# Splits moved at the start of a fused attention and feed-forward kernel, and its last activations and PSUM banks reordered

**Profiler page.** How to read it: one execution, slowest core, us unless ns; L and a number is a source line. 1 busy time by engine, 2 the same in 40 slices (tenths; PEclk the granted TensorE clock), 3 DMA queues, 4 the chain that set the end, 5 groups by cost and what they waited for, 6 DMA issues and landing times.

```text
span 1977.5 us, 33604 instructions
## 1 busy us (share of the span) xinstructions
PE 1950.2 (99%) x11232; PEld 1860.2 (94%) x11232; DVE 1603.4 (81%) x2994; ACT 1007.4 (51%) x2338; POOL 1140.7 (58%) x1273
## 2 busy tenths in 40 slices
PE   8999999999999999999999999989999999999999
PEld 7899899999999999999999999989999999999998
DVE  7877887788877787877787887888888888888875
ACT  5565565555555555555555553344444444444442
POOL 6756665523435332444333335798888888887871
PEclk9999999999999999999999999999999999999999
DMA  6435434332332323333323324211111110111101
GB/s 205 139 97 177 153 122 135 127 109 89 125 117 92 129 92 111 112 119 103 108 90 109 124 77 131 66 33 33 40 36 33 33 33 33 33 33 33 33 1 67
DMA packets 93514, 174.54 MB, mean 88 GB/s; under 512 B 13264, under 2 KB 49760, under 8 KB 91296
## 3 DMA queue, kind: packets, MB, share of 16 engines
q1 hardware_dynamic: 93344, 172.39, 26.7%
HBM read 139.00 MB, written 33.36 MB: 87 GB/s over the span
## 4 chain that ended last, share of the span: by engine, by line
PE 89%; DVE 6%; issue 1%; ACT 1%; POOL 1%; DMA 0%; SPq 0%; DVEq 0%; ACTq 0%; POOLq 0%
PE psum L425 44%; PE psum L801 20%; PE psum L456 6%; PE psum L489 4%; PE psum L497 4%; PE psum L512 3%; PE psum L518 3%; PE psum L513 3%; PE psum L575 1%; DVE ysum L1482 1%; PE psum L528 1%; DVE tT_lo L1219 1%; DVE g L1449 0%; DVE g L1444 0%; ACT g L1025 0%
## 5 line engine op out<-in xcount | busy, mean ns | idle before, releaser
L909 ACT ACTIVATE work<-psum,stats,q_rstd 100x361 f32<-100x361 f32 x256 | 163.6, 650 | 169.3 <-DVE stats L1320 169.2
L1219 DVE TENSOR_TENSOR kaT_lo<-psum,kaT_hi 128x488 fp32r<-128x488 f32 (+2 forms) x384 | 213.8, 612 | 38.9 <-ACT kaT_hi L849 38.9
L425 PE MATMUL psum<-wk,ctxT_hi 128*122 128x512 f32 x768 | 240.9, 395 | 0.0
L1909 POOL TENSOR_TENSOR inter_lo<-g,inter_hi 128x400 fp32r<-128x400 f32 x128 | 143.5, 1126 | 125.6 <-ACT inter_hi L849 124.7
L849 ACT CAST kaT_hi<-psum 128x488 fp32r<-128x488 f32 (+2 forms) x384 | 178.8, 540 | 51.4 <-PE psum L497 50.7
L1753 POOL TENSOR_TENSOR k_ss<-k_ss,power 122x4 f32<-122x4 f32 x192 | 193.8, 1009 | 16.0
L1751 POOL TENSOR_SCALAR k_ss<-k_ss 122x4 f32<-122x4 f32 x192 | 37.0, 193 | 269.6 <-DVE k_ss L1275 269.6
L1310 DVE TENSOR_REDUCE stats<-psum 100x2 f32<-100x722 f32 x128 | 115.7, 904 | 80.1 <-PE psum L456 80.1
L425 PE MATMUL psum<-inter_hi,down_hi 128*128 128x400 f32 x512 | 176.7, 345 | 3.6 <-POOL inter_lo L1909 2.4
L425 PE MATMUL psum<-inter_lo,down_hi 128*128 128x400 f32 x512 | 176.2, 344 | 0.0
L425 PE MATMUL psum<-inter_hi,down_lo 128*128 128x400 f32 x512 | 175.9, 344 | 0.0
(11 more groups left out here) (267 smaller groups left out, 6156.2 us busy)
## 6 DMA issues: line engine op xcount, KB each, us to landing
head_w<-spill_sq SPq DMA_DIRECT2D x48, 512.0 KB, 3.5
head_w<-spill_so SPq DMA_DIRECT2D x46, 512.0 KB, 3.8
wk<-spill_sk SPq DMA_DIRECT2D x12, 1024.0 KB, 4.8
wv<-spill_sv SPq DMA_DIRECT2D x48, 256.0 KB, 2.8
spill_so<-head_w SPq DMA_DIRECT2D x16, 512.0 KB, 3.0
spill_sq<-head_w SPq DMA_DIRECT2D x14, 512.0 KB, 3.0
wk_raw<-in_ctxT SPq DMA_DIRECT2D x12, 361.0 KB, 3.9
spill_sk<-wk SPq DMA_DIRECT2D x4, 1024.0 KB, 6.2
```

The source lines that it names most:

```text
L425: last = e.matmul(out, a_, b_, start=begins and i == 0, stop=ends and i == len(passes) - 1)
L909: e.activation(attn[h][:, 0:SKV], bank[3 + h][0:SQ, 0:SKV], ACT.Exp, bias=st[:, h:h + 1], scale=rq[:, i * QH + h:i * QH + h + 1], accum_ou ...
L1219: e.tensor_tensor(dst, src, high.bitcast(F32), ALU.subtract).then_inc(S[sem], 1)
L1909: e.tensor_tensor(il[:, :], gact[n % 3][:, :], ih[:, :].bitcast(F32), ALU.subtract).then_inc(S["il"], 1)
```

**Starting point.**

- Median of 3 runs: 1980.84 us (1976.94 to 1981.91)
- Profiled execution: its time: 1979.3 us
- Profiled execution: span: 1977.5 us
- TensorE (PE) busy: 1950.2 us, 99%
- VectorE (DVE) busy: 1603.4 us, 81%
- GpSimd (POOL) busy: 1140.7 us, 58%
- ScalarE (ACT) busy: 1007.4 us, 51%
- PE idle in 15 to 20 us, granted clock there: 2.85 us, 0.80
- PE idle in 20 to 25 us, granted clock there: 0.00 us, 0.86
- PE idle in 50 to 60 us: 2.28 us
- PE idle in 60 to 100 us: 1.63 us

**Reference program.**

```python
x = x + xattn(layernorm(x), ctx_1024)        # x (16, 100, 512), ctx (16, 361, 256)
x = x + ffn(layernorm(x))

# xattn: 16 heads of 128
q, k, v = h @ Wq, ctx @ Wk, ctx @ Wv         # Wq (512, 2048), Wk and Wv (256, 2048)
q, k = rmsnorm(q, gq), rmsnorm(k, gk)        # per head
out = softmax(q k^T / sqrt(128)) v @ Wo      # Wo (2048, 512)

# ffn: 4-bit codes with a scale per 32 inputs, dequantised to float32
gate, up = x @ Wg^T, x @ Wu^T                # 512 -> 4096
out = (gelu_tanh(gate) * up) @ Wd^T          # 4096 -> 512
```

**Modification.** Four things. In the prologue GpSimd waits for the fourth normalisation (`xn1` at 4) before it makes the low parts of the first two head weights. In the first units the split of the value weights 0 and 1 (and the load and store that go with it) moves from unit 0 to unit 2, two sums of key squares in unit 0 are taken ahead of the transposed attention, and the third query of quad 1 is multiplied in two parts in unit 2, its eviction and squares moving to unit 3. At the end VectorE gates activation n-2 before it makes the argument of n-1, splits n-2 itself instead of GpSimd, and makes its last three held additions after the last activation. The last eleven down products take four PSUM banks in turn instead of two.

```diff
@@ -53,6 +53,7 @@
             ("c", "S4", "B22"), ("a", "A22", "T4"))
 NP = len(PRODUCTS)
 HELD = 3
+TAIL = 4 * STEPS - 8 + 8 * PAIRS - HELD
 WARM = 28
 GELU_C = 0.7978845608028654
 GELU_A = 0.044715
@@ -148,7 +149,7 @@
     quad, i = u // GB, u % GB
     if quad >= NQUAD:
         return []
-    return [4 * quad, 4 * quad + 1] if i == 0 else [4 * quad + 2, 4 * quad + 3] if i == GB - 1 else []
+    return [4 * quad, 4 * quad + 1] if u in (2, GB, 2 * GB, 3 * GB) else [4 * quad + 2, 4 * quad + 3] if i == GB - 1 else []
 
 
 def norm2_at(u):
@@ -405,6 +406,9 @@
             return raw_more if (h, r) == (1, 0) else raw
 
         def down_bank(q):
+            if q >= TAIL:
+                r = (q - TAIL) % 4
+                return role_bank(r, PAIRS - 1, "b") if r < 2 else bank[4 + r][:, 0:CT]
             return bank[4 + q % 4 if q < 4 * STEPS - 4 else 6 + q % 2][:, 0:CT]
 
         def row_half(tile, z):
@@ -677,7 +681,7 @@
                     query(1, 1, 7, (0, 1))
                 elif u == 2:
                     query_evicted(1, 1)
-                    query(1, 2, 7)
+                    query(1, 2, 7, (0, 1))
                 if i == 0 and quad > 0:
                     e.wait_ge(S["oTl"], 4 * (quad - 1) + 1)
                     value_of(quad - 1, 2, 7)
@@ -717,7 +721,7 @@
                     elif i in (1, 2):
                         e.wait_ge(S["x1"], 4 * (quad - 1) + i)
                     norm_transposed(norm2_at(u - 1), 2, 6)
-                if u < 2:
+                if u < 3:
                     query(1, i, 7, (2, 3))
                 elif i == 0 and more:
                     e.wait_ge(S["oTl"], 4 * (quad - 1) + 3)
@@ -762,7 +766,9 @@
                 if q < 4:
                     e.wait_ge(S["x3l"], c + 1)
                 else:
-                    e.wait_ge(S["yadd"], q - 3 if q < 4 * STEPS - 4 else q - 1)
+                    e.wait_ge(S["yadd"], q - 3 if q < 4 * STEPS - 4 or q > TAIL + 3 else q - 1 if q < TAIL else TAIL)
+                if TAIL <= q < TAIL + 2:
+                    e.wait_ge(S["inter"], block_index(PAIRS - 1, 0) + 1)
                 wh, wl = (t[:, :].rearrange("p (z n) -> p z n", z=2) for t in weight[2][jt % 2])
                 matmul3(down_bank(q), [(wh[:, z, cols(c, P)], wl[:, z, cols(c, P)], activated(parts[z])[0][:, :], activated(parts[z])[1][:, :])
                                        for z in range(2)]).then_inc(S["down"], 1)
@@ -1039,7 +1045,7 @@
             for u in range(UNITS - 1):
                 quad, i = u // GB, u % GB
                 more = quad + 1 < NQ
-                if i in (1, 2) and more:
+                if i in (1, 2) and more or u == 3:
                     query(quad + 1, i - 1, 7)
                 for h in range(QH):
                     exponential(u, h)
@@ -1060,7 +1066,8 @@
                         e.wait_ge(S["d_wk"], 16 * (quad + 2))
                         e.wait_ge(S["d_ks"], 16 * (quad + 1))
                         hi(wk[0], wk_raw[:, :, :], "wkh")
-                    query(quad + 1, i, 7)
+                    if u != 2:
+                        query(quad + 1, i, 7)
                 if u == UNITS - 4:
                     split_x(0)
                 elif u == UNITS - 2:
@@ -1526,8 +1533,8 @@
                     inverse(u, h, h)
                     normalise_attn(u, h)
                 key_sums(u + 1, 0)
+                key_sums(u + 1, 1)
                 if u > 0:
-                    key_sums(u + 1, 1)
                     key_sums(u + 1, 2)
                 if g + 1 < NG and v in (10, 11):
                     ln1_moments(coming + 2 * (v - 10))
@@ -1536,7 +1543,6 @@
                     value_lo(quad - 1, 1, 6)
                 transposed_attn(u)
                 if u == 0:
-                    key_sums(1, 1)
                     key_sums(1, 2)
                 normalise_keys(u + 1, 0)
                 normalise_keys(u + 1, 1)
@@ -1545,7 +1551,7 @@
                     value_lo(quad - 1, 3, 6)
                 elif i in (1, 2) and quad > 0:
                     add_output(quad - 1, i - 1 if more else 2 * i - 1, 6)
-                if i >= 2 and more:
+                if i >= 2 and more and u != 2:
                     query_lo(quad + 1, i, 7)
                 attended(u, 0)
                 normalise_keys(u + 1, 2)
@@ -1729,14 +1735,15 @@
             n = block_index(PAIRS, 0)
             q = 4 * STEPS - 8 + 8 * PAIRS
             gelu(n - 2)
+            gated(n - 2)
             argument(n - 1)
-            gated(n - 2)
-            down_add(q - 3)
+            e.wait_ge(S["ih"], n - 1)
+            e.wait_ge(S["il"], n - 2)
+            ih, il = activated(n - 2)
+            lo(il[:, :], gact[(n - 2) % 3][:, :], ih[:, :], "il")
             gelu(n - 1)
-            down_add(q - 2)
             gated(n - 1)
-            down_add(q - 1)
-            for d in range(8):
+            for d in range(-HELD, 8):
                 down_add(q + d)
 
         def gpsimd_program(e):
@@ -1927,6 +1934,7 @@
 
             for b in range(GB):
                 ln_rstd(1, b)
+            e.wait_ge(S["xn1"], GB)
             head_lo(0)
             head_lo(1)
             for t in range(KT):
@@ -2089,7 +2097,7 @@
                         for k in range(2):
                             block_lo(jt + 1, k, i)
             n = block_index(PAIRS, 0)
-            inter_lo(n - 2)
+            e.wait_ge(S["il"], n - 1)
             inter_lo(n - 1)
 
         def sync_program(e):
```

**Estimate beforehand.** TensorE was taken to bound the kernel, busy 1950.2 of 1977.5 us, leaving 27.3 idle. Terms 2.2 + 0.7 + 0.9 - 0.3 = 3.5 us gave 1977.3 us, under 0.3%; the strongest slower case was about 1987 us.

**After the run.** Change in run time: -0.2%.

The kernel after takes 1975.37 us (median of 17 runs, 1974.41 to 1977.51) against 1979.97 us before, measured beside it (17 runs, 1976.25 to 1981.91): a ratio of 0.998, 95% interval [0.9974, 0.9987], about 4.6 us less. The profiled execution took 1974.74 us, with a span of 1972.9 us.

A forecast was written before the change was run, and what follows sets the result against it.

The forecast's parts named there:

- The normalisation held by GpSimd: Prologue: behind the new wait the last normalisation takes about 0.54 instead of 2.72 us; first query starts 2.2 us sooner.
- The clock behind the gap: Prologue: with a shorter gap, some of the 1.3 us lost by the first query's slow matmuls returns; 0.7 us counted.
- The first units: Units 0 to 3: moving 2.4 us of value splits removes most of two TensorE waits; 0.9 us net gain.
- the strongest way to become slower: Units 2 and 3: value splits beside weight splits stretch normalisations up to 0.9 us a head, eight heads; about 1987 us.
- The divided query: First units: multiplying the query in parts gains a little, counted within the 0.9 us net.
- The end: End: four banks remove a 0.84 us wait, but postponed additions may hold a later product 0.4 more; loss of 0.3.
- The step that carried the forecast: End: gating before the argument makes ScalarE's tangent and the cast behind it slip 0.6 us; VectorE's faster split only offsets that.

**Why the prediction was right.**

The forecast was 3.5 us less, within 0.3%; measured are 4.6 us less (ratio 0.998 [0.9974, 0.9987]). The main cause is the wait in the prologue: with that one wait added to the kernel before, and nothing else, the time was 1976.04 against 1979.94 us, ratio 0.9982 [0.9973, 0.9991].

- **The normalisation held by GpSimd: forecast 2.2 us, right in the mechanism.** VectorE's last normalisation in the prologue took 2.72 us beside two GpSimd subtractions and takes 0.55 behind the wait. With the wait alone the first query started 2.18 us sooner after the start of the normalisation; with the whole change it was 1.73, since TensorE was still at its key products when the normalisation ended. One more trace supports the cause: in a kernel with only the value splits moved, where the normalisation happened to slip in between the two subtractions, it took 1.52. So none, one or two GpSimd instructions in front make 0.55, 1.52 and 2.72 us. In both slow cases VectorE ended just after the last GpSimd instruction in front of it (0.29 us after it in the kernel before, 0.28 with the value splits moved), which looks like being held until that instruction ends and not like being slowed. The Trainium skill's page "GPSIMD Engine Reference", section "Key points", says that GpSimd shares its SBUF interfaces with VectorE and contends with VectorE instructions in a two-port mode or with two SBUF inputs. The trace agrees where it can: VectorE's subtractions with one input in PSUM took 1.05 us for two beside the same GpSimd work, as they did without it (1.04), and a product with two SBUF inputs took 1.12 us beside GpSimd against 0.16 elsewhere; in which mode the normalisation ran, no row shows.
- **The clock behind the gap: forecast 0.7 us, the mis-sized term.** The forecast took half of the 1.3 us that the first slow matmuls cost, not knowing whether a shorter gap would do. It was all: first query to first sum of squares went from 7.98 to 6.63 us. With 18 idle transposes put into the gap of the kernel before, and the normalisation still at 2.77 us, this stretch was 6.64 us, so the gap was the cause. A shorter gap was enough: after the change TensorE still waits 1.42 us there, and loses nothing. The granted clock of 15 to 25 us was 0.80 and 0.86 before, that is partly at the lower of the two levels (1.2 against 2.4 GHz), and 1.00 after. The Trainium skill's page "TensorE: Matmul & The Clock Gate", Part 1, says that the level follows how busy the engine has lately been; these traces agree (0.80 and 0.86 with the gap, 1.00 with the gap filled).
- **The first units: forecast 0.9 us, measured 1.12.** Without the value splits beside them the four normalisations of attention in unit 1 fell from 4.21 to 1.68 us, and TensorE's waits of 0.51, 0.75 and 0.60 us went. Unit 3 gave back about 1.1: the first two normalisations there rose from 0.72 to 2.60 us and the transposes behind them from 1.04 to 2.16 (1.85 with the value splits alone moved). The forecast had named this as the strongest way to become slower, with 0.9 us for each of eight heads; it came to about a sixth of that. Its 1987 us for that case is what the profiled 1979.3, 7.2 for the heads and 0.3 for the end make, without the prologue's gain; from the median 1980.84, with 2.9 us for the prologue, it would have been 1985.4.
- **The divided query: "gains a little" was wrong.** With that edit alone in the kernel before, the stretch from the first sum of squares to the end of unit 3 stayed at 70.14 us (70.15 before): the wait of 0.96 us for the transposed keys became one of 0.83 for the transposed attention. Beside the moved value splits it rather cost 0.3 to 0.5 us: the same stretch took 68.52 us with the value splits alone, and 69.03 and 68.83 in two kernels with the divided query as well. The squares of that query are split by GpSimd in unit 3 then, next to the slow normalisations; that this is the reason was not tried.
- **The end: forecast a loss of 0.3 us, measured 0.41.** Four banks removed the bank wait of 0.84, and the next product stood 1.11 us for the split of its operand; it started 4.51 us after the first held product (4.49 before), and the one behind it came 0.31 later than before, held by a postponed addition. With the end's edits alone in the kernel before, the loss was 0.43 us. The step that carried the forecast, that ScalarE's cast slips behind a tangent which itself slips behind the gating, is shown: with that cast put ahead of that tangent the stretch fell from 13.49 to 12.62 us.

The prologue's 3.08 (1.73 and 1.35), the units' 1.12 and the end's loss of 0.41 make 3.8 us between the two profiled executions. That this lies so near the forecast's 3.5 is in part luck: in this trace the normalisation's term fell 0.5 short and the clock's was 0.65 more. Another 0.77 lie elsewhere: 0.29 in when the loads land, which other traces show to vary by more, and 0.48 in the 1864 us behind unit 3, where nothing was reordered. The three traces of kernels with the value splits moved are the shortest there, by 0.4 us on average; whether that belongs to the change stays open. One thing may add to the median beyond these traces: with unit 1's waits in place, two of five traced kernels (before with the prologue's wait alone, and with the end's edits alone) had a granted clock of 0.66 and 0.67 in the 5 us behind them and lost 1.5 us; none of the three with the value splits moved did. Each was the longest of its kernel's runs (1977.95 of 11 runs, 1982.12 of 10). The runs of the kernel before spread over 5.7 us and those after over 3.1, which would fit; how often the kernel before does so in its runs is open.

**What to carry to other kernels.**

Look in the timeline for a VectorE instruction between SBUF tiles that takes several times its own usual time, and for the GpSimd instruction that ends just before it does; holding back GpSimd's less urgent work by one semaphore is cheap, but work that is moved goes on colliding where it lands. At the end of a program follow the last operand through all engines before adding banks: a freed bank is worth nothing while a cast stands behind another instruction in its engine's queue. Splitting work in order to fill a wait pays only if it does not uncover another wait that it used to cover.

**What the hardware showed unexpectedly.**

- A gap of 2.29 and 1.28 us, with 0.56 us of transposes between, cost 1.35 us of clock on top of itself; with 0.25 and 0.62 us idle in the same place nothing was lost, nor with 0.32 and 1.28 us (the prologue's wait added alone) or a single 1.42 (the kernel after). The waits of unit 1 (0.5, 0.8, 0.6 and 0.9 us within 13 us) cost 1.5 us of clock in two traces and nothing in three; what decides it, these traces do not show.
- The collision also hits tiny VectorE instructions: the product of 100x2 statistics with two SBUF inputs took 0.16 us elsewhere and 1.12 us beside GpSimd (at 47 us after).
